# Flamingo block: the self attention's mask added on VectorE instead of by TensorE

**Profiler page.** The page is one execution under the profiler, slowest core; times in us unless marked ns, Lnnn a source line. Parts: engine busy times, 40 slices in busy tenths (PEclk is TensorE's granted clock), DMA queues, the critical chain, the costliest instruction groups (busy, mean ns, idle before and its releaser), DMA issues.

```text
span 248.2 us, 3608 instructions; the slowest of 8 cores (246.5 to 248.2 us)
## 1 busy us (share of the span) xinstructions
PE 216.4 (87%) x1172; PEld 164.7 (66%) x1172; DVE 155.4 (63%) x366; ACT 140.9 (57%) x354; POOL 94.9 (38%) x77
## 2 busy tenths in 40 slices
PE   1799897999489898888989899999999879699695
PEld 0563685988385677664567677788766558487584
DVE  1742869966837865567667967454500469969942
ACT  2415884456345789922164787657744679388221
POOL 6110022302303798912226595582760153255200
PEclk9999997999959999999999999999999999799999
DMA  4999945201877111002006924434031899500000
GB/s 94 315 368 334 338 128 170 84 0 38 236 223 215 53 38 52 0 0 84 0 3 213 262 100 128 127 128 129 0 127 36 291 288 315 214 3 0 0 0 24
DMA packets 8994, 32.02 MB, mean 129 GB/s; under 512 B 2320, under 2 KB 2832, under 8 KB 8976
## 3 DMA queue, kind: packets, MB, share of 16 engines
q1 hardware_dynamic: 8976, 31.79, 40.8%
HBM read 31.66 MB, written 0.13 MB: 128 GB/s over the span
## 4 chain that ended last, share of the span: by engine, by line
PE 58%; DVE 18%; ACT 8%; issue 7%; POOL 7%; DMA 1%; SPq 0%; ACTq 0%; DVEq 0%
PE banks L627 22%; PE banks L936 6%; PE banks L947 5%; PE banks L635 5%; DVE w_raw_r L1023 3%; ACT w_hi L414 3%; POOL work L365 2%; PE banks L701 2%; PE banks L914 2%; POOL w_raw_r L342 2%; DVE hidden L1122 2%; PE banks L631 2%; POOL work L381 2%; ACT work_r L403 2%; PE banks L684 1%
## 5 line engine op out<-in xcount | busy, mean ns | idle before, releaser
L342 POOL TENSOR_TENSOR w_raw_r<-w_raw,w_hi 128x512 fp32r<-128x512 f32 (+3 forms) x16 | 28.9, 1806 | 22.5 <-ACT w_hi L414 22.5
L414 ACT ACTIVATE w_hi<-w_raw 128x768 fp32r<-128x768 f32 (+4 forms) x37 | 35.1, 952 | 0.0
L1023 DVE TENSOR_TENSOR w_raw_r<-w_raw,w_hi 128x768 fp32r<-128x768 f32 (+2 forms) x24 | 29.9, 1257 | 2.5 <-ACT w_hi L414 2.5
L469 ACT ACTIVATE silu_out<-banks 128x256 f32<-128x256 f32 (+1 forms) x33 | 12.5, 381 | 27.3 <-PE banks L627 24.9
L335 POOL TENSOR_TENSOR st<-st,neg_half 128x1 f32<-128x1 f32 (+1 forms) x14 | 7.9, 567 | 51.7 <-DVE st L988 51.7
L381 POOL TENSOR_TENSOR work<-work 128x512 f32<-128x512 f32 x9 | 15.4, 1707 | 22.3 <-DVE work L1305 19.5
L403 ACT ACTIVATE work<-banks 128x512 f32<-128x512 f32 x26 | 15.2, 598 | 14.6 <-PE banks L936 7.5
L403 ACT ACTIVATE work_r<-banks 128x512 fp32r<-128x512 f32 (+1 forms) x27 | 15.6, 577 | 11.5 <-PE banks L877 4.6
L1122 DVE SCALAR_TENSOR_TENSOR hidden<-silu_out,wexp,banks 128x128 f32<-128x128 f32 x48 | 14.4, 341 | 10.9 <-ACT silu_out L469 10.9
L701 PE MATMUL banks<-ident,hidden 128*128 128x128 f32 x65 | 13.6, 292 | 8.8 <-DVE hidden L1122 5.8
L627 PE MATMUL banks<-work_r 128*128 128x256 f32 x96 | 19.0, 326 | 0.6 <-DVE work_r L1310 0.6
(11 more groups left out here) (208 smaller groups left out, 578.5 us busy)
## 6 DMA issues: line engine op xcount, KB each, us to landing
w_raw<-in_weights SPq DMA_DIRECT2D x18, 768.0 KB, 7.6
w_raw<-in_weights SPq DMA_DIRECT2D x20, 512.0 KB, 5.2
work<-in_weights SPq DMA_DIRECT2D x6, 768.0 KB, 14.7
w_raw<-in_weights SPq DMA_DIRECT2D x2, 384.0 KB, 13.3
tables<-in_tables SPq DMA_DIRECT2D x1, 576.0 KB, 12.3
on_all<-in_on_all SPq DMA_DIRECT2D x1, 404.0 KB, 8.0
x<-in_x SPq DMA_DIRECT2D x1, 256.0 KB, 4.3
work<-in_ctx SPq DMA_DIRECT2D x1, 128.0 KB, 2.2
```

What stands on the lines that cost most here:

```text
L342: ins = pool.tensor_tensor(part(j, 1)[:, c], raw_chunk(j)[:, c], f32(part(j, 0))[:, c], ALU.subtract)
L414: ins = act.activation(part(j, 0)[:, c], raw_chunk(j)[:, c], ACT.Copy)
L1023: ins = dve.tensor_tensor(part(j, 1)[:, c], raw_chunk(j)[:, c], f32(part(j, 0))[:, c], ALU.subtract)
```

**Starting point.**

| | before |
|---|---|
| median of 3 runs | 250.29 us (250.26 to 250.32) |
| profiled execution | 250.38 us |
| its span, slowest core | 248.2 us |
| busy share PE / PEld / DVE / ACT / POOL | 87% / 66% / 63% / 57% / 38% |
| self attention's pairs (the reductions at L1334) | 126.6 to 177.5 us of the span |
| mask products in it | 32, of 128x256 each |
| granted TensorE clock in 116 to 188 us | 1.00 |

**Task.**

```python
def _L1_ffn_ref(hidden_states, ...):
    ...
    h = _rmsnorm(hidden_states, ln1_w)
    q = (h @ Wq).reshape(B, S, NH, HD)      # S 256, NH 32, HD 128
    k = (h @ Wk).reshape(B, S, KVH, HD)     # KVH 4
    v = (h @ Wv).reshape(B, S, KVH, HD)
    q = _rope(q, pos)
    k = _rope(k, pos)
    ...
    scores = jnp.einsum('bqhd,bkhd->bhqk', q, k) / jnp.sqrt(jnp.float32(HD))
    causal = jnp.tril(jnp.ones((S, S), dtype=bool))
    scores = jnp.where(causal[None, None], scores, jnp.float32(-1000000000.0))
    attn = jax.nn.softmax(scores, axis=-1)
    o = jnp.einsum('bhqk,bkhd->bqhd', attn, v).reshape(B, S, NH * HD) @ Wo
    x = resid + o
    ...
```

**Modification.** The matmul that added the mask is dropped from both heads of each pair. VectorE's one reduction over the pair becomes two operations, one a head: each reads the scores in PSUM and the float32 mask in SBUF, writes the negated masked scores to the probability buffer in SBUF, and keeps their minimum as the shift. ScalarE takes the exponentials in place in that buffer, with a scale of -1, each head after its own signal. TensorE's wait for a free score bank is now on VectorE's operations and not on the exponentials, and the wait for a free probability buffer has moved from ScalarE to VectorE.

```diff
--- before.py
+++ after.py
@@ -577,11 +577,9 @@
             for i in range(T):
                 v_hi(i)
             def exponentials(p):
-                act.wait_ge(s["nm"], p + 1)
-                if p >= 4:
-                    act.wait_ge(s["ptr"], p - 3)
                 for e in range(2):
-                    act.activation(prob[p % 4][:, e, :], bank(p % 2, e * S, (e + 1) * S), ACT.Exp,
+                    act.wait_ge(s["nm"], 2 * p + e + 1)
+                    act.activation(prob[p % 4][:, e, :], prob[p % 4][:, e, :], ACT.Exp, scale=-1.0,
                                    bias=shift[:, p % 4, e:e + 1], accum_out=sums[:, p % 4, e:e + 1]).then_inc(s["ex"], 1)
             def phi(p):
                 act.wait_ge(s["ptr"], p + 1)
@@ -920,12 +918,11 @@
                 if p in (0, PAIRS // 2):
                     pe.wait_ge(s["rope_lo"], 2 if p else 1)
                 if p >= 2:
-                    pe.wait_ge(s["ex"], 2 * (p - 1))
+                    pe.wait_ge(s["nm"], 2 * (p - 1))
                 for e in range(2):
                     o = bank(p % 2, e * S, (e + 1) * S)
-                    product3(o, lambda l: q_t[q % 2][l][:, 2 * (p % 2) + e, :],
-                             lambda r: k_t[r][:, q * QUAD * G // NH, :], stop=False)
-                    last = pe.matmul(o, ident16[:, :], mask16[:, P:XB], start=False, stop=True, skip_group_check=True)
+                    last = product3(o, lambda l: q_t[q % 2][l][:, 2 * (p % 2) + e, :],
+                                    lambda r: k_t[r][:, q * QUAD * G // NH, :])
                 last.then_inc(s["sc"], 1)
             def weighted_values(q):
                 pe.wait_ge(s["phi"], 2 * q + 2)
@@ -1331,8 +1328,11 @@
                 if slot < PAIRS:
                     p = slot
                     dve.wait_ge(s["sc"], p + 1)
-                    dve.tensor_reduce(shift[:, p % 4, :], bank(p % 2).rearrange("p (e c) -> p e c", e=2), AX.X, ALU.max,
-                                      negate=True).then_inc(s["nm"], 1)
+                    if p >= 4:
+                        dve.wait_ge(s["ptr"], p - 3)
+                    for e in range(2):
+                        dve.tensor_tensor_reduce(prob[p % 4][:, e, :], bank(p % 2, e * S, (e + 1) * S), mask32[:, P:XB], -1.0,
+                                                 SENTINEL, ALU.add, ALU.min, shift[:, p % 4, e:e + 1]).then_inc(s["nm"], 1)
                 q = quad_at(slot, Q_AT + 1)
                 if q is not None:
                     rotate(ROPE.index(f"q{q}"))
```

**After the run.** The edit saved 0.6% of the run time.

The changed kernel takes 0.994 of the time before, with a 95% interval of 0.9917 to 0.9963: some 1.5 us off 250.3 us. Its executions took between 248.71 and 249.37 us. (Some executions of every kernel here fall in a disturbed state in which one die runs at a lower clock; they are left out of this and of all comparisons.) The profiled execution took 249.25 us, with a span of 247.5 us on core 0.

What follows compares the result with a forecast made beforehand. It took the query pipeline, with VectorE full, to bound the self attention up to about 141 us, then TensorE alone to about 177 us. 250.3 - 2.7 - 0.2 + 0.5 = 247.9 us, range 246.6 to 249.8 us.

Steps and rivals of the forecast that it cites:

- The limit in the late part: Scores from 141.47 to about 177 us: TensorE alone is the chain, and a mask product there is worth 0.12 us.
- eleven pairs lie in the part that TensorE bounds, so 22 x 0.12 = 2.7 us come off: Scores from 141.47 us on: dropping the mask products of eleven pairs saves 2.7 us.
- VectorE's price: Ahead of 141 us: two operations at 0.44 us replace the 683 ns reduction, on the chain twice, about 0.5 us back.
- Two more products ahead of that part: Ahead of 141.47 us: two more dropped mask products stand on the chain, another 0.2 us off.
- The wait for a probability buffer moved to VectorE, and ScalarE off the chain: Self attention: the moved buffer wait costs nothing; ScalarE starts on the first head a little sooner, off the chain.
- The gain should pass through: Behind the self attention: chain through norm and router, and late weight loads, follow the stage's end, so the gain stays.
- The way to the slower side: VectorE-bound pairs: two passes, about 0.8 us a head, cost some 4 us against 2.9 saved: 251.4 us; slower 0.10.

**Why the prediction was right in direction and 0.9 us off in size.**

The forecast was 247.9 us, 2.4 us less than before. "The stage" below is the time from the keys' rotation ahead of the first pair of heads to the row scaling behind the self attention, 72.73 us before and 70.99 us after, read on one core; heads go in 16 pairs, 0 to 15.

**The main cause.** The kernel got 1.5 us faster because 18 of the 32 mask products, those of pairs 7 to 15, left a part in which TensorE is the limit. With the change made in those pairs alone the stage was 2.01 us shorter; with the products put back on TensorE, and all the rest of the change kept, the whole gain was gone (0.25 us longer than before). What VectorE does in place of them fits into its idle time there: from pair 7 on the kernel with the products put back stayed 0.25 us behind and lost no more.

**The limit in the late part: right.** The forecast was that the chain there is TensorE alone and that a product is worth 0.12 us and not the 283 ns of its record. The 18 late products gave 2.20 us up to the last pair, 0.122 us each.

**The step that failed: "eleven pairs lie in the part that TensorE bounds, so 22 x 0.12 = 2.7 us come off".** With all 32 products dropped and nothing added on VectorE, the stage became 1.95 us shorter, so even without VectorE's price 2.7 us were not to be had. Pair 6 started at the same time as before to 0.01 us. Pairs 5 and 6 stood on the chain of waits as TensorE's, but VectorE's queue was right behind: busy 6.91 of 7 us, its operations without a pause between them, rotations of queries and weight splits among them. When TensorE got faster the chain went over to VectorE and to the sum on GpSimd that follows the rotation, up to 148.2 us instead of 141.6 us. With 2.2 us of VectorE's weight splits moved from this part to a later one, in both kernels and with no work left out, the change was worth 2.27 us instead of 1.74 us in the stage, and 2.47 us instead of 1.95 us at the last pair. That is 0.5 us more, what four products are worth, and as many as pairs 5 and 6 have, which the forecast counted and which brought nothing. Then TensorE was alone on the chain from 17.5 us into the stage on, instead of 26.0 us, and on pair 6 VectorE waited 0.24 us for TensorE. So the load on VectorE in this part, and what follows from it, made four products worthless. Two things stay open: the move also shortened GpSimd's sums that ran beside the splits, and no run tells their share from that of the queue. And the products of pairs 0 to 4 stayed without worth even then (pair 5 started 0.19 us later than in the kernel before with the same move).

**Two more products ahead of that part, 0.2 us: wrong.** Pair 0 starts 0.20 us earlier, and pair 1 at the old time to 0.01 us, as TensorE now waits for VectorE's rotations before the projection of queries that comes next.

**VectorE's price, 0.5 us in the front: mechanism right, size off in two factors.** A pair costs 0.08 us more of the queue and not 0.2 us: the two records of an operation, 417 and 83 ns, overlap with what follows. But it is paid by four pairs and not by two, between pair 1, which starts at the old time, and pair 6, which is 0.38 us late. Pairs 1 and 3 are the two that the forecast had, with the reduction on the chain. Pairs 4 and 5 come to them, since the queue has no pause there, and pair 2 costs nothing, as VectorE idles for 1.7 us behind it. With the change in pairs 0 to 6 alone the stage was 0.27 us longer. The front part as a whole was forecast at -0.2 + 0.5 = +0.3 us and was +0.27 us, so this is not where the forecast went off; but the two misses cancel here, which is luck.

**The wait for a probability buffer moved to VectorE, and ScalarE off the chain: right.** VectorE's new operations wait for TensorE's scores alone, never for its transposes. ScalarE's exponentials got slower, 499 ns from 472 ns, and the stage did not show it in the middle. What the forecast did not price is that VectorE, and no longer ScalarE's exponentials, frees a score bank for TensorE. With the products dropped and the old release kept, pair 15 started 0.3 us later behind pair 14 than with the whole change made in the late pairs. So the 2.20 us at pair 15 need the new release too. What it is worth at the end of the stage no run shows.

**"The gain should pass through": nearly.** Of 1.95 us at the last pair 1.74 us were left at the end of the stage. Here TensorE's transposes wait for GpSimd's products (L387), which stand behind a weight split on GpSimd (L342). The timeline of the changed kernel's core 0, GpSimd and TensorE:

```profile
178.12 1.83 POOL L342 TENSOR_TENSOR w_raw_r<-w_raw,w_hi 128x768 fp32r<-128x768 f32 x1 [0.28 <-ACT w_hi L414]
...
179.90 2.05 POOL L387 TENSOR_TENSOR work<-work 128x512 f32<-128x512 f32 x2
...
181.00 0.42 PEld L912 LDWEIGHTS banks<-ident,work 128*128 128x128 f32 x4 [0.25 <-POOL work L387]
...
182.00 0.66 PE L912 MATMUL banks<-ident,work 128*128 128x128 f32 x4 [0.34 <-POOL work L387]
```

Two waits, 0.25 + 0.34 us, stand where the kernel before had one of 0.39 us, for ScalarE. The 0.2 us between them is what was lost. This is read from the traces; no run moved that split on GpSimd.

The sum: -2.20 (late products) + 0.27 (front) + 0.2 (end of the stage) = -1.73 us, against 1.74 us measured; the forecast had -2.7 + 0.3 + 0 = -2.4 us. The whole kernel shows 1.5 us of it, with an interval from 0.9 to 2.1 us, so the last 0.2 us of the forecast's miss lie within the scatter.

**The way to the slower side did not happen.** It needed an operation of 0.8 us a head; it took 0.34 us of the queue.

**What to carry to other kernels.**

A chain of waits shows who was last, not by how much. Before you multiply a saving by the number of times that it stands on the chain, look at the busy time of the other engines in that stretch: where a second one is at 6.9 of 7 us, see whether it ever waits there for the engine that you relieve. Here it did not, and the saving was worth nothing; with 2.2 us of its work moved away it waited 0.24 us, at the same busy time, and the saving counted. Price a small operation by the spacing of starts in a full queue (0.34 us), not by the length of its records (0.50 us). And where the kernel's time scatters by more than the effect, measure from one instruction to another on the same core: here it repeated to 0.06 us, while the interval of the kernel's ratio was 1.2 us wide.

**What the runs showed of the hardware.**

**GpSimd's sum takes 2.2 us or 1.3 us, depending on what VectorE does beside it.** When a weight split of 1.21 us was moved away from VectorE's place behind pair 3, the sum on GpSimd that had run beside it, 128x512 with both operands in SBUF, became shorter. The same sum in the changed kernel (core 0) and with the splits moved (core 4):

```profile
139.58 2.20 POOL L381 TENSOR_TENSOR work<-work 128x512 f32<-128x512 f32 x1 [2.10 <-DVE work L1302]
```

```profile
136.82 1.29 POOL L382 TENSOR_TENSOR work<-work 128x512 f32<-128x512 f32 x1 [2.10 <-DVE work L1303]
```

The start of GpSimd's next operation says the same, 2.16 and 1.25 us after that of the sum. In the first, VectorE ran a split with both operands in SBUF from 139.42 us on, for 1.21 us; in the second it ran the new operations and rotations, whose one operand is in PSUM. So the new operation does not slow GpSimd, although it also reads the mask in SBUF. The Trainium skill, page "SBUF — State Buffer", section "SBUF: two separate sides", says that VectorE and GpSimd share one pair of ports, and that a VectorE operation with two SBUF inputs, if it starts first, holds it for its whole length against a GpSimd operation that reads SBUF. The trace agrees: the split started 0.16 us before the sum, and the sum took 0.91 us more.

**An operation with an accumulator is two records on VectorE too**, 417 and 83 ns. The Trainium skill, page "VectorE: DVE Perf Modes", section "Two Vector instructions with no wait between them", says that such an operation is a main instruction and an accumulator read. The trace agrees, and shows that the second record does not add its 83 ns to the spacing: the starts are 0.34 us apart, less than the 0.42 us of the main one.

**The granted clock falls in some cores behind the self attention, and the slowest core is one of them.** From the row scaling to the last VectorE operation it is 50.4 to 50.5 us on cores whose clock stays up, in all kernels, and 51.6 to 52.0 us on cores where it falls once. In the profiled executions that were 2 of 8 cores before and 4 of 8 in the changed kernel. With the change in the late pairs alone it was 7 of 8, five of them at 52.9 us; core 0, one of the five, shows a second fall (a granted clock of 0.76 from 232 to 238 us). Core 0 of the changed kernel and then core 1 of the kernel before, busy times, the third number from the end is the granted clock:

```profile
208.00:214.00 6.00, 3.84 (x22) 2.73 (x21) 6.00 (x9) 3.81 (x9) 3.49 (x1) 1.00 0.90 327
214.00:220.00 6.00, 6.00 (x28) 5.00 (x28) 4.45 (x8) 3.12 (x7) 0.65 (x1) 0.72 0.00 0
```

```profile
208.00:214.00 6.00, 3.84 (x21) 2.71 (x19) 6.00 (x7) 4.02 (x8) 3.49 (x1) 1.00 0.98 344
214.00:220.00 6.00, 6.00 (x38) 5.24 (x37) 5.71 (x12) 4.49 (x9) 1.34 (x1) 1.00 0.05 20
```

A mean of 0.72 is part of the time at 1.2 GHz and the rest at 2.4 GHz. TensorE had been busy for 3.84 of 6 us ahead of it in both, and in one the clock fell. Whether the change makes this fall more frequent is open: one profile of each kernel can't tell it. It is the likely reason why the kernel with the change in the late pairs alone, whose stage is 2.01 us shorter, gained only some 1.2 us: in its profiled execution, of 250.3 us, the slowest core took 52.9 us behind the stage. Its other executions have no trace, so that is not shown.
